# Graph layers and routed experts on one core: order of row gathers, matrix loads and degree reads, and added unread products

**Trace summary.** One profiled execution on the slowest core, in us unless ns is written; L12 is line 12 of the kernel. 1 busy time (PEld: TensorE's weight loads), 2 busy tenths in 40 slices (PEclk: granted clock), 3 DMA queues, 4 the chain that ended last, 5 costly groups with the idle time before them and its releaser, 6 DMA issues.

```text
span 1113.1 us, 17995 instructions
## 1 busy us (share of the span) xinstructions
PE 1054.3 (95%) x6444; PEld 1006.0 (90%) x6444; DVE 619.0 (56%) x1090; ACT 426.9 (38%) x934; POOL 190.3 (17%) x192
## 2 busy tenths in 40 slices
PE   4999999999999999999999999999999569999995
PEld 3999999999999999999999999999999469999994
DVE  6668888888752344334323533274222468878883
ACT  4555444443311222211111111164332257777672
POOL 5500000000000002000200020002342124454532
PEclk9999999999999999999999999999999759999998
DMA  6422133213227560004201420276565077999971
GB/s 187 98 90 74 53 108 107 65 45 108 71 71 235 157 176 22 1 9 150 76 1 47 135 76 1 56 244 184 162 185 190 38 283 239 312 312 290 313 211 29
DMA packets 72793, 144.95 MB, mean 130 GB/s; under 512 B 12822, under 2 KB 51667, under 8 KB 68209
## 3 DMA queue, kind: packets, MB, share of 16 engines
q1 hardware_dynamic: 61041, 112.50, 31.6%
q0 software_dynamic: 10976, 30.74, 10.7%
q10 hardware_dynamic: 672, 0.32, 0.1%
HBM read 108.40 MB, written 42.96 MB: 136 GB/s over the span
## 4 chain that ended last, share of the span: by engine, by line
PE 86%; DVE 4%; issue 3%; DMA 2%; PEld 2%; ACT 1%; DVEq 1%; POOL 0%; SPq 0%; POOLq 0%; ACTq 0%; PEldq 0%
PE ps L1467 20%; PE ps L963 14%; PE ps L1539 10%; PE ps L2105 9%; PE ps L1506 9%; PE ps L1198 7%; PE ps L2126 6%; PE ps L809 4%; PE ps L2091 2%; PEld ps L733 1%; PE ps L908 1%; DVE key_hot L802 1%; PE ps L1525 1%; DMA self_part<-self_d 1%; DVE dinv_row L1111 1%
## 5 line engine op out<-in xcount | busy, mean ns | idle before, releaser
L1429 POOL TENSOR_TENSOR s_rows<-s_rows,b1t 125x1368 f32<-125x1368 f32 (+3 forms) x9 | 23.7, 2649 | 576.3 <-DMA s_rows<-in_x 576.3
L816 DVE TENSOR_TENSOR adj<-ps,adj 125x250 f32 x212 | 88.0, 415 | 41.7 <-PE ps L809 33.2
L963 PE MATMUL ps<-h_lo,w_hi 128*128 128x418 f32 x336 | 108.5, 371 | 0.0
L963 PE MATMUL ps<-h_hi,w_hi 128*128 128x418 f32 x336 | 100.3, 379 | 0.0
L1506 PE MATMUL ps<-z_hi,adj 125*125 125x342 f32 (+1 forms) x300 | 95.1, 322 | 1.7 <-issue 0.9
L1506 PE MATMUL ps<-z_lo,adj 125*125 125x342 f32 (+1 forms) x300 | 94.3, 319 | 0.0
L963 PE MATMUL ps<-h_hi,w_lo 128*128 128x418 f32 x336 | 93.5, 359 | 0.0
L2196 DVE TENSOR_TENSOR w_lo<-w_raw,w_hi 128x2048 fp32r<-128x2048 f32 x34 | 77.8, 2288 | 25.4 <-ACT w_hi L2151 22.3
L1198 PE MATMUL ps<-adj,y_hi 125*128 125x416 f32 (+1 forms) x240 | 85.8, 358 | 3.0 <-DVE dinv_row L1111 1.3
L1198 PE MATMUL ps<-adj,y_lo 125*128 125x416 f32 (+1 forms) x240 | 85.4, 356 | 0.0
L809 PE MATMUL ps<-key_hot,src_hot 125*125 125x250 bf16 x424 | 80.8, 271 | 3.2 <-DVE adj L816 3.0
(11 more groups left out here) (299 smaller groups left out, 2655.2 us busy)
## 6 DMA issues: line engine op xcount, KB each, us to landing
w_raw<-in_L_ffn_ew SPq DMA_DIRECT2D x34, 1024.0 KB
xin<-in_x SPq DMA_DIRECT2D x10, 448.0 KB
t_d<-xn SPq DMA_DIRECT2D x10, 448.0 KB
base<-x_d POOLq DMA_DIRECT2D x10, 448.0 KB, 4.1
out<-base POOLq DMA_DIRECT2D x10, 448.0 KB, 3.5
y_d<-y_hi SPq DMA_DIRECT2D x7, 625.0 KB
y_d<-y_lo SPq DMA_DIRECT2D x7, 625.0 KB
self_d<-self SPq DMA_DIRECT2D x7, 625.0 KB
```

The lines of the kernel that those rows point to most:

```text
L816: e.tensor_tensor(cols, ps[0:P, 5 + b % 2, 0:KW].rearrange("p (t w) -> p t w", t=NT), cols, ALU.add).then_inc(self.took, 1)
L963: mm = e.matmul(BANK(m, own, c), wt[:, own, k, :], ht[:, k, a:a + w], start=(k == 0 and p == 0), stop=(k == KT - 1 and p == 2))
L1429: e.tensor_tensor(cols, cols, b1t[:, 0:w].rearrange("p (a n) -> p a n", a=1).to_broadcast([P, n, w]), ALU.add).then_inc(s_x, 1)
```

**Old kernel.**

- median of 3 runs: 1111.27 us (1110.81 to 1112.63)
- profiled execution, its own time: 1114.81 us
- its span: 1113.1 us
- TensorE busy, share of the span: 95%
- VectorE, ScalarE, GpSimd busy: 56%, 38%, 17%
- mean granted TensorE clock: 0.977
- granted clock, 862 to 874 us: 1.00
- granted clock, 878 to 914 us: 0.50
- granted clock, 918 to 1100 us: 1.00

**Reference program.**

```python
deg = segment_sum(ones, edge_dst, N); deg_inv = 1.0 / maximum(deg, 1.0)
agg = segment_sum(h[edge_src], edge_dst, N)
layer(h) = h @ W_self + (agg * deg_inv[:, None]) @ W_neigh + b
g = layer1(relu(layer0(layernorm(x)))); x = x + g
t = layernorm(x)
logits = silu(t @ rw1 + rb1) @ rw2 + rb2            # 8 experts
w = softmax over the top 2 logits of each row
y = t + sum over e of w[e] * (silu(t @ ew1[e] + eb1[e]) @ ew2[e] + eb2[e])
out = x + y
```

**Patch.** It does three things. VectorE takes the maxima of all three degree banks first and the reciprocals after them, with a semaphore of their own. SyncE's queue issues the loads in another order: after the first matrices of steps 0 and 1 and the first of the second kind, it waits for the gathered rows of step 1 as well, and only then goes on. TensorE gets products of width 512 whose sums nobody reads: 16 before the choice of experts is ready, 34 and 14 around the placing of row numbers, 5 and 4 around the first step's transposes. Lists of waits in other engines follow.

```diff
--- before.py
+++ after.py
@@ -880,6 +880,7 @@
         s_deg = sem("s_deg")
         s_big = sem("s_big")
         s_drow = sem("s_drow")
+        s_inv = sem("s_inv")
         over = {}
         TURNS = {9: 0, 12: 1, 14: 2}
         HIGHS = {10: 0, 13: 1, 15: 2}
@@ -1107,8 +1108,9 @@
             e.wait_ge(s_deg, 6)
             for c, (a, w) in enumerate(COLS):
                 e.tensor_scalar(yT[:, a:a + w], ps[:, 3 + c, 0:w], 1.0, None, ALU.max).then_inc(s_drow, 1)
-                e.wait_ge(s_drow, 2 * c + 1)
-                e.reciprocal(dinv_row[:, a:a + w], yT[:, a:a + w]).then_inc(s_drow, 1)
+            for c, (a, w) in enumerate(COLS):
+                e.wait_ge(s_drow, c + 1)
+                e.reciprocal(dinv_row[:, a:a + w], yT[:, a:a + w]).then_inc(s_inv, 1)
 
 
 
@@ -1235,7 +1237,7 @@
         def _(e):
             big = over["big"]
             e.wait_ge(t_free, 3 * KT + 1)
-            aggregate(e, FIRST, held[0][:2], big, lambda c: e.wait_ge(s_drow, 6) if c == 2 else None, z2_full)
+            aggregate(e, FIRST, held[0][:2], big, lambda c: e.wait_ge(s_drow, 3) if c == 2 else None, z2_full)
             e.wait_ge(own_out, 3 * KT + 3)
 
             for i in range(KT - 1):
@@ -1256,6 +1258,8 @@
                     e.wait_ge(z2_full, 3 * n + c + 1)
                     if n > 0:
                         e.wait_ge(h_h, 3 * n + c - 2)
+                    else:
+                        e.wait_ge(s_inv, c + 1)
                     e.tensor_tensor(layer_out[:, a:a + w], ps[:, banks[c], 0:w], dinv_row[:, a:a + w], ALU.mult).then_inc(part_done, 1)
                     e.wait_ge(part_done, 3 * n + c + 1)
                     e.tensor_tensor(layer_out[:, a:a + w], layer_out[:, a:a + w], self_[:, a:a + w], ALU.add)\
@@ -1955,8 +1959,15 @@
             e.activation(less[:], less[:], ACT.Exp).then_inc(g_act, 1)
             e.activation(rstd[0:1, 0, 3:4], zero[0:1, :], ACT.Silu)
 
+        def keep_busy(e, times):
+
+            for _ in range(times):
+                e.matmul(ps[0:P, 3, 0:512], before_b[:], all_b[:, 0:1].to_broadcast([P, 512]), start=True, stop=True)
+
         @on("tensor")
         def _(e):
+            e.wait_ge(g_c, 19 + NT)
+            keep_busy(e, 16)
             e.wait_ge(g_dve, 1)
             flat_sel = lambda c: sel[:, c].rearrange("p t n -> p (t n)")
             for c in range(TOP):
@@ -1967,6 +1978,7 @@
             e.wait_ge(g_dve, 2)
             e.matmul(ps[0:P, 2, 0:NX], counts[:], same_b[:], start=True, stop=True).then_inc(g_pe, 1)
             e.matmul(ps[0:P, 7, 0:NT * NX], counts[:], later_b[:], start=False, stop=True).then_inc(g_pe, 1)
+            keep_busy(e, 34)
             e.wait_ge(g_dve, 3)
             for i in range(ALLC):
                 if i % NT == 0:
@@ -1974,7 +1986,7 @@
                 mm = e.matmul(ps[:, 4, 0:NB_], place_hot[:, i, :], block_tok[:, i, :], start=(i == 0),
                               stop=(i == ALLC - 1))
             mm.then_inc(g_pe, 1)
-
+            keep_busy(e, 14)
 
         def slot_weights(e):
             e.wait_ge(g_dve, 8)
@@ -2033,9 +2045,13 @@
                 load(0, expert_of(s), s, s)
             for b in range(BLOCKS(0)):
                 e.wait_ge(m_xin[0][b], 16)
-            for s in range(2):
-                load(1, expert_of(s), s, s)
-            for s in range(2, NS):
+            load(1, expert_of(0), 0, 0)
+            for b in range(BLOCKS(1)):
+                e.wait_ge(m_xin[1][b], 16)
+            load(0, expert_of(2), 2, 0)
+            load(1, expert_of(1), 1, 1)
+            load(1, expert_of(2), 2, 0)
+            for s in range(3, NS):
                 x = expert_of(s)
                 for w in range(2):
                     load(w, x, s, s % 2)
@@ -2126,7 +2142,10 @@
                                 mm = e.matmul(ps[:, 4 + 2 * b + half, :], ht[:, u, j, 128 * b:128 * b + 128],
                                               wt[:, u, j, 512 * half:512 * half + 512], start=(n == 1), stop=(n == 3 * HK))
                         mm.then_inc(m_g2, 1)
-            turn(0, 0, 0)
+            turn(0, 0, 0, range(0, 2))
+            keep_busy(e, 5)
+            turn(0, 0, 0, range(2, 4))
+            keep_busy(e, 4)
             skewed(e, NS, head, tail)
 
         def more(s):
```

**Outcome.** About level: a run takes 0.36% less time than it did.

| | before | after |
|---|---|---|
| median of 20 runs | 1114.25 us (1110.07 to 1122.75) | 1112.04 us (1108.08 to 1119.45) |
| ratio after to before | | 0.9964, 95% interval 0.9947 to 0.9981 |
| profiled execution, its own time | 1114.81 us | 1114.38 us |
| its span | 1113.1 us | 1112.6 us |
| TensorE busy | 95% | 96% |

The change makes the kernel faster. The ratio puts the gain at 0.36%, about 4.0 us (0.19 to 0.53%); the two medians lie only 2.2 us apart and the two means 3.2 us, so the size of the gain is known no better than its interval. Single executions of one kernel differ by about 1%, so the traces are compared stretch by stretch, not by their spans.

A forecast was written before the change was run, and what follows sets the result against it. Where the change acts, TensorE was taken to wait for short serial work of other engines, mostly at half clock after the router. Sum: 1.3 + 6.6 - 2 = 5.9 us gained, giving 1105.3 us; range 1102 to 1109.

The forecast's parts named there:

- The degree reads (1.3 us carried to the end): First aggregation: TensorE's 1.3 us wait for a PSUM bank held until the last reciprocal goes, and all 1.3 us reach the end.
- If the clock stays up: First expert step: with the products filling the waits, each half takes 2.63 us instead of 5.35 and 5.01, 5.1 us less.
- the 6.6 us for the stretch: Router's end to second expert step: that step begins near 909.7 us instead of 916.3, 6.6 us earlier.
- the way to slower: Clock drops at the router's sparse end and stays low; the 34 products take some 15 us; about 1117 us, chance 0.05.
- The wait for the second step's rows (taken as gone): Ahead of the second step's transposes: the 2.6 us wait goes, as rows no longer share DMA engines with three later matrices.
- VectorE's chain (step 1 at 909.7 us): Before the second expert step: VectorE's remaining matrix and row groups last to about 909.5 us, so not all of 7.7 us arrives.
- The second fall (2 us): In the new wait of some 3 us ahead of the second expert step, the clock probably falls again, costing 2 us.

**Why the prediction was right in its direction and wrong in its time.**

**The main cause of the measured outcome.** The gain is small because most of what the forecast saw in the stretch between the router and the second expert step did not come. The forecast had 6.6 us there, less 2 us for a fall of the clock behind it; the trace of the change shows 37.95 us for that stretch against 39.80 before, 1.85 us less. TensorE's clock still fell to 1.2 GHz as the unread products began, and once more in the wait for the next rows. When seven more products filled the thin end of the router, the clock stayed up, the stretch took 32.52 us, and the kernel took 0.9939 (0.9904 to 0.9974) of the time before, where the unaltered change beside it took 0.9979 (0.9951 to 1.0008). The two intervals overlap; the traces differ by 5.1 us in that stretch, which is 0.46% of the kernel, and over the twelve runs of each the mean clock has a median of 0.991 with the filled end and 0.987 without.

What the 0.36% is made of was not separated. The stretch is 1.9 and 2.2 us shorter in two traces of the change, and the degree reads bring some 1.1 us in the mean; together that is about 3 us, within the 2.1 to 5.9 us measured. But with the new loads and the products and without the degree reads the ratio was 0.9993 (0.9961 to 1.0024), and with the degree reads alone 1.0011 (0.9984 to 1.0038): neither can be told from no change.

**The level.** The forecast of 1105.3 us (5.9 us off 1111.27 us is 1105.4 us) started from the median of three runs. Twenty runs of the same kernel have a median of 1114.25 us, 3.0 us more. The forecast gain was 0.53% and the measured one 0.36%; counted from 1111.27 us the measured ratio would give 1107.3 us, within the range of 1102 to 1109 us. So the level accounts for the miss of the range, at 1112.04 us. The size of the gain is a miss of its own.

**The degree reads (1.3 us carried to the end).** The forecast carried the whole wait for the last reciprocal to the kernel's end. It was right at its place and too sure of the end. The wait is gone, and the load that follows this aggregation starts 12.8 to 12.9 us after its first product in six traces with this part, 14.5 us in four without. By the start of the second layer the mean gain over six and four traces is 1.1 us in a spread of 3 us and more, with waits of 0.4 to 1.3 us for loads and for nothing recorded further on.

**"If the clock stays up."** This is the step that failed: the 6.6 us for the stretch rested on it, and 1.85 us came. The forecast made it the likely case and put its failure into the way to slower, at 1117 us. In four of the five traces with these 16 products and an unfilled router the clock fell just as they began or in their midst, and they took 5.2 to 5.3 us, not 3.7. It did not stay low as that rival had it: it was back after some 3.4 us, the 34 products took 7.6 us and fitted, and the row numbers came 1.3 us late, not 10. In the fifth trace, of a kernel without the degree reads and with the same products, it did not fall: 3.6 us for the products and 32.84 us for the stretch. The Trainium skill (TensorE: Matmul & The Clock Gate, "What's actually happening") says that the window in which TensorE's activity is watched is free-running and does not reset when a kernel starts. By that the same instructions could meet it at different points, and the two courses of one code agree with it; no run here tests it. The 20 runs of the change fit two courses: the seven with a mean clock of 0.990 or more have a median of 1108.75 us, the other thirteen 1112.37 us. This is a correlation, not a test.

**The wait for the second step's rows (taken as gone).** This step failed too: it was 1.97 us instead of 2.64. The last block of rows still landed 8.6 us after its issue, while it shared the DMA engines with the second matrix of step 0. Held until the rows had landed, that matrix let them land after 5.7 us and the wait went, but ScalarE and VectorE then had the matrix late and TensorE waited 4.69 us ahead of step 1 instead. The order of loads alone shortened the stretch by 2.9 us and the products alone by 1.9 us, both together by 1.9 us: in all three the second half of step 0 ran at half clock (5.01 us).

**VectorE's chain (step 1 at 909.7 us).** The forecast let VectorE's splitting of matrix and rows end the stretch. That is right where nothing else is later. From the router's end the forecast had 33.2 us; the two traces in which the products ran at full clock show 32.8 and 32.5 us. In the change's own trace this chain starts 1.5 us later after the router than before (25.45 against 23.96 us), and TensorE, held by the wait for rows and by the half clock, ends the stretch.

**The second fall (2 us).** The forecast put it into the wait ahead of the second step, at a price that it took from no row. It came earlier, in the wait for the rows, and cost twice that: the second half of step 0 took 5.01 us, where a half at full clock takes 2.6 to 2.9, and the transposes on its two sides 1.94 and 1.73 us instead of about 0.9 each. In the trace whose products ran at full clock it came there as well, but the half took 3.45 us. With the router's end filled it did not come at all, though TensorE waited 2.01 us ahead of step 1.

**What stays open.** Why the clock fell in some executions and not in others of the same instructions was not found. Why the rows landed after 8.6 us with the products alone and after 11.3 us with the degree reads alone, under the same order of loads, was not tried. Nor was the stop near 609 us, which varies from 0.4 to 2.6 us between executions with and without each part.

**What to carry to other kernels.**

Try products that only keep the clock up where TensorE's work begins to thin, not only where it stops: in this kernel filling 1.6 us of small waits ahead of the gap was worth 5.1 us behind it, where 16 products right after the thin stretch ran mostly at half clock in four of five traces and held up the real ones queued behind them. A higher mean clock is not yet a gain: the products alone raised its median from 0.976 to 0.988, and the kernel took 1.0000 (0.9977 to 1.0023) of the time before. Price such a change by two courses, with the fall and without, and read from several traces which one comes. When executions of one kernel differ by 1%, take the level from many runs and compare traces from one fixed event to the next, not by their spans.

**What the runs showed of the hardware that was not expected.**

- The clock stayed low for two very different lengths. In four traces it fell at the 16 products of width 512 and was back after 3.4 us (877.9 to 881.3 us in the change's). It stayed at half for 10 us while TensorE was busy nearly all the time with transposes and products of width 128 (905.2 to 915.4 us in the change's trace), and also with eight products of width 512 in place of the 16: there it was low from 873.1 to 883.4 us, through 3.6 us of those eight and nearly 4 us of the 34 behind them. What sets the length was not tried.
- It fell in or just behind short waits: 1.5 us into a wait of 1.97 us in the change's trace (903.7 to 905.7 us), and at the end of one of 0.95 us in the trace without the degree reads (at 900.8 us).
- The last block of the second step's rows landed 5.7 us after its issue with one matrix held back, and 6.8 to 8.6 us in five traces with the new order of loads. With the old order it was 8.6 us in one kernel and 11.3 us in another, so the order of the loads alone does not set it.
- The time from step 1's first product to the span's end was 196.8 us before and with the change, but 202.5 and 204.7 us in the profiles of the products alone and of the degree reads alone. With the products alone TensorE's last product came no later after step 1 than before (184.5 us, 184.3 before) and the last scatters of output rows ended late; with the degree reads alone the scatters were late too and TensorE waited 2.9 us besides. So a single span says little about changes of a few microseconds.
